# Query remainders and input normalisations moved from VectorE to GpSimd, one copy from a DMA to ScalarE, and the schedule's positions changed

**Profile.** One profiled execution on the slowest core, in us unless ns is written; L12 is line 12 of the kernel. 1 busy time (PEld: TensorE's weight loads), 2 busy tenths in 40 slices (PEclk: granted clock), 3 DMA queues, 4 the chain that ended last, 5 costly groups with the idle time before them and its releaser, 6 DMA issues. The chain is left out here.

```text
span 239.7 us, 3419 instructions; the slowest of 8 cores (236.6 to 239.7 us)
## 1 busy us (share of the span) xinstructions
PE 221.1 (92%) x1209; PEld 150.2 (63%) x1209; DVE 122.7 (51%) x207; ACT 110.1 (46%) x192; POOL 135.7 (57%) x124
## 2 busy tenths in 40 slices
PE   8969999998999919899999899999999999999994
PEld 2425544543553414358777688888888888888883
DVE  2798786866768780454179154431441243134304
ACT  3687786874689724530554233332433233333100
POOL 4225767974669954700465858566656755665220
PEclk9996799999999985999999999999999999999999
DMA  6366413475436000839997000000000000000004
GB/s 159 95 175 175 108 25 99 101 210 145 107 98 213 0 3 0 261 99 268 315 295 257 1 3 0 0 0 0 3 0 0 0 3 0 0 0 0 3 0 175
DMA packets 15624, 20.34 MB, mean 85 GB/s; under 512 B 2700, under 2 KB 8872, under 8 KB 15608
## 3 DMA queue, kind: packets, MB, share of 16 engines
q1 hardware_dynamic: 15608, 20.13, 28.9%
HBM read 13.68 MB, written 1.05 MB: 61 GB/s over the span
## 5 line engine op out<-in xcount | busy, mean ns | idle before, releaser
L672 DVE TENSOR_REDUCE negmax<-ps_s 128x1 fp32r<-128x512 f32 x64 | 42.2, 687 | 13.6 <-PE ps_s L849 13.0
L489 POOL TENSOR_TENSOR arena<-probs,arena 128x512 fp32r<-128x512 f32 x30 | 38.7, 1292 | 17.2 <-ACT arena L591 17.2
L591 ACT ACTIVATE arena<-probs 128x512 fp32r<-128x512 f32 x30 | 19.0, 634 | 55.6 <-PE ps_s L792 21.8
L561 ACT ACTIVATE probs<-ps_t 128x512 f32<-128x512 f32 x64 | 36.6, 595 | 16.6 <-PE ps_t L870 16.1
L849 PE MATMUL ps_s<-arena 96*128 96x512 f32 x64 | 32.2, 504 | 3.6 <-DVE negmax L672 2.2
L494 POOL TENSOR_TENSOR arena<-hv,arena 128x512 fp32r<-128x512 f32 x16 | 21.2, 1323 | 24.5 <-DVE arena L777 24.5
L471 POOL TENSOR_TENSOR sdn_raw<-probs 128x512 f32<-128x512 f32 x16 | 20.4, 1273 | 17.7 <-ACT probs L561 16.4
L870 PE MATMUL ps_t<-arena 97*128 97x512 f32 x64 | 28.3, 444 | 1.1 <-ACT arena L553 0.7
L849 PEld LDWEIGHTS ps_s<-arena 96*128 96x128 f32 x64 | 12.9, 202 | 18.1 <-issue 8.3
L790 PE MATMUL ps_t<-xt,arena 128*128 128x512 f32 (+1 forms) x64 | 23.6, 369 | 0.5 <-ACT hv L610 0.5
L790 PE MATMUL ps_s<-xt,arena 128*128 128x512 f32 (+1 forms) x64 | 23.4, 365 | 0.1
(11 more groups left out here) (158 smaller groups left out, 410.3 us busy)
## 6 DMA issues: line engine op xcount, KB each, us to landing
arena<-arena SPq DMA_DIRECT2D x82, 64.0 KB, 2.0
probs<-in_L_ffn_Wgate SPq DMA_DIRECT2D x5, 512.0 KB, 10.6
probs<-in_L_ffn_Wup SPq DMA_DIRECT2D x5, 512.0 KB, 11.6
probs<-in_L_ffn_Wdown SPq DMA_DIRECT2D x5, 512.0 KB, 12.0
xa<-in_x SPq DMA_DIRECT2D x4, 256.0 KB, 2.9
ct<-in_ctx SPq DMA_DIRECT2D x4, 256.0 KB, 4.3
sup_raw<-in_L_ffn_Ws_up SPq DMA_DIRECT2D x1, 1024.0 KB, 8.3
sdn_raw<-in_L_ffn_Ws_down SPq DMA_DIRECT2D x1, 1024.0 KB, 7.8
```

Source lines behind the costliest of these rows:

```text
L489: gp.tensor_tensor(shaped(w_slot(u)[:, 1, :], src), src, shaped(w_slot(u)[:, 0, :], src).bitcast(F32), ALU.subtract).then_inc(wlo_rdy, 1)
L561: nc.scalar.activation(probs[:, g % 2, h % HG, c, :], ps_t[c % 2][:], ACT.Exp).then_inc(t_free, 1)
L591: nc.scalar.activation(shaped(w_slot(u)[:, 0, :], src), src, ACT.Copy).then_inc(whi_rdy, 1)
L672: v.tensor_reduce(negmax[:, h % 2, c:c + 1], ps_s[c % 2][:], axis=AX.X, op=ALU.max, negate=True)\
```

**Starting point.**

| what | before |
|---|---|
| median of 3 runs | 241.5 us (240.87 to 241.6) |
| the profiled execution: its own time, span of its slowest core | 241.5 us, 239.7 us |
| spans of the 8 cores | 236.6 to 239.7 us |
| TensorE busy | 221.1 us (92%) |
| GpSimd busy | 135.7 us (57%) |
| VectorE busy | 122.7 us (51%) |
| ScalarE busy | 110.1 us (46%) |

**Task.**

```python
def attn(q, k, v):            # b=16, d=c=256, m=n=512, 8 heads of 32 rows
    qh = q.reshape(b * h, d // h, m)
    kh = k.reshape(b * h, d // h, -1)
    vh = v.reshape(b * h, c // h, -1)
    qk = jnp.einsum('bdm,bdn->bmn', qh, kh) * scale      # scale = 1/sqrt(32)
    sm = jax.nn.softmax(qk, axis=-1)
    return jnp.einsum('bmn,bcn->bcm', sm, vh).reshape(b, c, m)

def ffn(x):                   # 6 routed experts of width 256, shared width 512
    gate = xf @ Wg + bg
    w = ...                   # softmax over the 6 largest of 8 gates, routed part
    g = jnp.einsum('td,ndh->tnh', xf, Wgate) + bgate
    u = jnp.einsum('td,ndh->tnh', xf, Wup) + bup
    eo = jnp.einsum('tnh,nhd->tnd', silu(g) * u, Wdown) + bdown
    share = silu(xf @ Ws_up + bs_up) @ Ws_down + bs_down
    return jnp.einsum('tnd,tn->td', eo, w) + share

x = x + tanh(g_xattn[0]) * attn(layernorm(x), ctx, ctx)
x = x + tanh(g_ffn[0]) * ffn(layernorm(x))
```

**Patch.** Of the first group, the query remainders of heads 1 to 3 are subtracted by GpSimd (before by VectorE); head 0's stays on VectorE and reads the high part from `qst` where ScalarE put it. Head 0's key remainder is copied into its stack by ScalarE (before by a DMA). The input normalisations of groups 1 to 3 run on GpSimd (before on VectorE). The positions in `plan()` are new throughout, and the warm-up has 35 matmuls (before 28); of the 22 entries of `FILLS` 14 lie inside the 94 slots, as many as before.

```diff
--- before.py
+++ after.py
@@ -55,25 +55,25 @@
 SHIFT = 5
 PRESUM = 1
 
-TAILS = ((1, 0, 2, 2, 9, 12, 7, 9, 11, 12, 17, 19, 20, 21),
-         (1, 0, 3, 6, 8, 12, 3, 3, 10, 14, 18, 22, 28, 28),
-         (1, 5, 3, 6, 11, 11, 5, 5, 13, 14, 19, 21, 23, 25),
-         (3, 0, 5, 0, 1, 7, 5, 9, 12, 17, 18, 19, 19, 22))
-VALS_AT = (2, 23, 35, 64)
-STAT_AT = (10, 26)
-PREP_AT = (1, 24, 31)
-STACKS = (32, 3, 5, 6)
-SMALL = 28
-BIAS = 53
-ZERO = 72
-DERIVE = 84
-SPLITS = (54, 54, 56, 57, 61, 65)
-UP_FILL = (85, 92, 84, 83)
-WARM = 28
-FILLS = (0, 0, 1, 3, 3, 5, 5, 6, 8, 11, 13, 15, 17, 24)
-ROWS_AT = (4, 5)
-SMALL_LD = 8
-SUP_LD = 11
+TAILS = ((2, 0, 2, 4, 4, 10, 4, 11, 12, 14, 16, 18, 19, 22),
+         (2, 2, 2, 4, 7, 13, 4, 11, 13, 14, 16, 23, 31, 32),
+         (1, 1, 3, 2, 5, 16, 7, 9, 10, 16, 16, 27, 28, 30),
+         (1, 1, 2, 6, 14, 17, 6, 11, 15, 17, 22, 22, 22, 22))
+VALS_AT = (0, 29, 55, 60)
+STAT_AT = (8, 28)
+PREP_AT = (0, 24, 34)
+STACKS = (31, 4, 6, 8)
+SMALL = 27
+BIAS = 51
+ZERO = 77
+DERIVE = 87
+SPLITS = (55, 56, 56, 58, 64, 81)
+UP_FILL = (88, 93, 89, 92)
+WARM = 35
+FILLS = (33, 4, 4, 3, 32, 30, 0, 11, 77, 28, 12, 6, 14, 21, 146, 149, 228, 215, 207, 205, 214, 199)
+ROWS_AT = (4, 4)
+SMALL_LD = 7
+SUP_LD = 4
 EXP_LD = 16
 
 
@@ -266,6 +266,7 @@
         ln1_mv, ln1_rs, qn_rdy, qh_rdy, q_rdy, kh_rdy, k0_rdy, k_rdy = (
             sem(n) for n in ("ln1_mv", "ln1_rs", "qn_rdy", "qh_rdy", "q_rdy", "kh_rdy", "k0_rdy", "k_rdy"))
         stk0 = [sem(f"stk0_{j}") for j in range(HG)]
+        low_rdy = sem("low_rdy")
         stk_dma = [sem(f"stk_dma{j}") for j in range(HG)]
         stk = [sem(f"stk{h}") for h in range(NH)]
         s_full, nm_rdy = sem("s_full"), sem("nm_rdy")
@@ -284,8 +285,8 @@
         wb_full, wb_rdy = sem("wb_full"), sem("wb_rdy")
         o_full, o_rdy, stored = sem("o_full"), sem("o_rdy"), sem("stored")
         N_SMALL = 10
-        N_ENGINE = [5] + [3] * (HG - 1)
-        N_DMA = [1] + [3] * (HG - 1)
+        N_ENGINE = [6] + [2] * (HG - 1)
+        N_DMA = [0] + [3] * (HG - 1)
 
         def exp_raw(e):
 
@@ -345,16 +346,15 @@
                 sp.dma_start(kst[b][STACK:AUG].bitcast(F32), ones_row.unsqueeze(1).to_broadcast((1, HG, D)))\
                     .then_inc(ld_ones, 16)
             sp.wait_ge(k0_rdy, 1)
-            for j in range(HG):
+            for j in range(1, HG):
                 rows = slice(HR * j, HR * j + HR)
                 sp.dma_start(kst[0][2 * HR:STACK, j, :].bitcast(F32), prep[0][rows, KL, :].bitcast(F32))\
                     .then_inc(stk_dma[j], 16)
-                if j > 0:
-                    sp.dma_start(kst[0][HR:2 * HR, j, :].bitcast(F32), prep[0][rows, KH, :].bitcast(F32))\
-                        .then_inc(stk_dma[j], 16)
-                    sp.wait_ge(qh_rdy, 1)
-                    sp.dma_start(qst[0][2 * HR:STACK, j, :].bitcast(F32), prep[0][rows, QH, :].bitcast(F32))\
-                        .then_inc(stk_dma[j], 16)
+                sp.dma_start(kst[0][HR:2 * HR, j, :].bitcast(F32), prep[0][rows, KH, :].bitcast(F32))\
+                    .then_inc(stk_dma[j], 16)
+                sp.wait_ge(qh_rdy, 1)
+                sp.dma_start(qst[0][2 * HR:STACK, j, :].bitcast(F32), prep[0][rows, QH, :].bitcast(F32))\
+                    .then_inc(stk_dma[j], 16)
 
             def restack(g, j):
 
@@ -441,6 +441,7 @@
             gp.memset(wr[:], 0.0).then_inc(consts, 1)
 
             ev = 0
+            before = (consts, 1)
             for piece in seq:
                 kind = piece[0]
                 if kind == "stat1":
@@ -453,13 +454,30 @@
                         pool.wait_ge(kh_rdy, g + 1)
                         gp.tensor_tensor(to[:, KL, :], ct[:, g, :], to[:, KH, :].bitcast(F32), ALU.subtract)\
                             .then_inc(k_rdy, 1)
+                        before = (k_rdy, g)
                 elif kind == "prep":
                     g = piece[1]
                     to = prep[g % 2]
                     if g > 0:
-
+                        if g == 2:
+                            pool.wait_ge(stk0[HG - 1], N_ENGINE[HG - 1])
+                            pool.wait_ge(low_rdy, HG - 1)
+                        elif g == 3:
+                            pool.wait_ge(q_rdy, 2)
+                        pool.wait_ge(ln1_rs, g + 1)
+                        gp.tensor_scalar(normed(g)[:], xa[:, g, :], mv1[:, 0:1], rs1[:], ALU.subtract, ALU.mult)\
+                            .then_inc(qn_rdy, 1)
                         pool.wait_ge(qh_rdy, g + 1)
                         gp.tensor_tensor(to[:, QL, :], normed(g)[:], to[:, QH, :].bitcast(F32), ALU.subtract).then_inc(q_rdy, 1)
+                        before = (q_rdy, g)
+                elif kind == "stack" and piece[1] > 0:
+                    j = piece[1]
+                    rows = slice(HR * j, HR * j + HR)
+                    pool.wait_ge(*before)
+                    pool.wait_ge(qh_rdy, 1)
+                    gp.tensor_tensor(qst[0][HR:2 * HR, j, :], qn[rows, :], prep[0][rows, QH, :].bitcast(F32), ALU.subtract)\
+                        .then_inc(low_rdy, 1)
+                    pool.wait_ge(low_rdy, j)
                 elif kind == "presum":
 
                     h, c = piece[1:]
@@ -474,6 +492,7 @@
                         pool.wait_ge(pre_done, h * (NC - 2) + c - 1)
                         gp.tensor_tensor(presum[:, j, :], presum[:, j, :], probs[:, g % 2, j, c, :], ALU.add)\
                             .then_inc(pre_done, 1)
+                    before = (pre_done, h * (NC - 2) + c)
                 elif kind == "resid" and piece[1] < G - 1:
                     g = piece[1]
                     pool.wait_ge(y_done, g + 1)
@@ -518,10 +537,8 @@
                     j = piece[1]
                     rows = slice(HR * j, HR * j + HR)
                     if j > 0:
-                        nc.scalar.activation(kst[0][0:HR, j, :], ct[rows, 0, :], ACT.Copy).then_inc(stk0[j], 1)
-                    act.wait_ge(qn_rdy, 1)
-                    for q in ((0, 2) if j == 0 else (0,)):
-                        nc.scalar.activation(qst[0][HR * q:HR * q + HR, j, :], qn[rows, :], ACT.Copy).then_inc(stk0[j], 1)
+                        for dst, src in ((kst, ct[rows, 0, :]), (qst, qn[rows, :])):
+                            nc.scalar.activation(dst[0][0:HR, j, :], src, ACT.Copy).then_inc(stk0[j], 1)
                 elif kind == "init":
                     act.wait_ge(consts, 1)
                     nc.scalar.activation(ident_r[:], ident[:], ACT.Copy).then_inc(inits, 1)
@@ -534,7 +551,14 @@
                             .then_inc(zeros, 1)
                 elif kind == "prep":
                     g = piece[1]
+                    if g == 0:
+                        act.wait_ge(k0_rdy, 1)
+                        nc.scalar.activation(kst[0][2 * HR:STACK, 0, :], prep[0][0:HR, KL, :].bitcast(F32), ACT.Copy)\
+                            .then_inc(stk0[0], 1)
                     act.wait_ge(qn_rdy, g + 1)
+                    if g == 0:
+                        for q in (0, 2):
+                            nc.scalar.activation(qst[0][HR * q:HR * q + HR, 0, :], qn[0:HR, :], ACT.Copy).then_inc(stk0[0], 1)
                     nc.scalar.activation(prep[g % 2][:, QH, :], normed(g)[:], ACT.Copy).then_inc(qh_rdy, 1)
                 elif kind == "small":
                     act.wait_ge(ld_small, N_SMALL * 16)
@@ -643,27 +667,17 @@
                 if kind == "stat1":
                     g = piece[1]
                     dve.wait_ge(ld_x[g], 16)
+                    wait(dve, qn_rdy, g)
                     stats(xa[:, g, :], mv1, ve1, float(HR), ln1_mv)
-                    if g == 0:
-
-                        dve.wait_ge(kh_rdy, 1)
-                        v.tensor_tensor(prep[0][:, KL, :], ct[:, 0, :], prep[0][:, KH, :].bitcast(F32), ALU.subtract)\
-                            .then_inc(k0_rdy, 1)
-                elif kind == "prep":
-                    g = piece[1]
-                    if g == 2:
-                        dve.wait_ge(stk0[HG - 1], N_ENGINE[HG - 1])
-                    elif g == 3:
-                        dve.wait_ge(q_rdy, 2)
-                    dve.wait_ge(ln1_rs, g + 1)
-                    v.tensor_scalar(normed(g)[:], xa[:, g, :], mv1[:, 0:1], rs1[:], ALU.subtract, ALU.mult).then_inc(qn_rdy, 1)
-                elif kind == "stack":
-
-                    j = piece[1]
-                    rows = slice(HR * j, HR * j + HR)
-                    dve.wait_ge(qh_rdy, 1)
-                    v.tensor_tensor(qst[0][HR:2 * HR, j, :], qn[rows, :], prep[0][rows, QH, :].bitcast(F32), ALU.subtract)\
-                        .then_inc(stk0[j], 1)
+                elif kind == "prep" and piece[1] == 0:
+                    dve.wait_ge(kh_rdy, 1)
+                    v.tensor_tensor(prep[0][:, KL, :], ct[:, 0, :], prep[0][:, KH, :].bitcast(F32), ALU.subtract)\
+                        .then_inc(k0_rdy, 1)
+                    dve.wait_ge(ln1_rs, 1)
```

(7 more changed lines are left out.)

**Effect.** New time over old: 0.9878, so faster.

| what | before | after |
|---|---|---|
| median | 241.5 us (240.87 to 241.6, 3 runs) | 238.27 us (238.04 to 238.97, 4 runs) |
| ratio to the kernel before | | 0.9878 [0.9846, 0.9911] |
| profiled execution: own time, span of its slowest core | 241.5, 239.7 us | 238.04, 236.3 us |

What follows compares the result with a forecast made beforehand. The prediction took VectorE's held scaling at the attention's end to bound the kernel, through TensorE's wait and the low clock: 7.2 us won, less 1 us at the start, about 6 off, less a little for gaps: 235.8 us, range 233.2 to 239.5.

Steps and rivals of the forecast that it cites:

- the 4.8 us wait: End of the attention: TensorE waits 4.8 us for the last row maxima, queued behind VectorE's 6.83 us second-layernorm scaling.
- the low clock behind it: Stretch after that wait: at granted clock 0.59, work of about 3.5 us takes 6, so 2.4 us more are lost.
- 7.2 us were to be won: End of the attention: both losses, the 4.8 us wait and the 2.4 us at low clock, should go.
- The 107 us: Part after the attention: TensorE does almost all of it without a gap, so a shorter kernel must come from the attention.
- moves the scaling from slot 61 to 70: Group 1's second-layernorm scaling goes behind the last score of slot 63, so no row maximum waits if it is held.
- head 1's first score comes near 16.5 us instead of 14.3: Start: head 1's query remainder queues on GpSimd behind group 1's normalisation and remainder, about 1.3 us each.
- the longer warm-up delays the start: Start: seven more warm-up matmuls at 0.21 us delay the first score by up to 1.5 us.
- wins most of the late start back by head 3, leaving 1 us: Heads 1 to 3: VectorE loses three remainders and later two normalisations, winning back most of 2 us; 1 us stays.
- the forecast 5.7 us: Whole kernel: 7.2 - 1 = about 6 us off, less a little for new gaps in group 3's tail; 235.8 us predicted.

**Why the time fell, and why by half of what was predicted.**

The main cause of the measured 1.2% is that one VectorE instruction is no longer held up by GpSimd at the end of the attention, less a start that the same change made later. Before, VectorE's scaling for the second layernorm of group 1 took 6.8 us instead of 0.55, because GpSimd ran without a gap until 87.3 us; TensorE waited 4.8 us for the row maxima behind it, and its granted clock in 90 to 96 us was 0.59 to 0.98 on the eight cores. In the changed kernel the scaling takes 1.3 us and that wait is gone. On the median of the eight cores this wins 7.1 us behind head 14, where the kernel had been 4.9 us late.

In the kernel before, the places of the weight splits decide the hold. A split is a copy on ScalarE and a subtraction on GpSimd, and where such a subtraction stands between the two additions of a head, the gap of 0.14 us between them is gone. With the new positions of the splits alone in the kernel before, the scaling took 3.2 us, the wait fell to 1.1 us and the time to 235.5 us, ratio 0.977. The remainder of the change therefore costs about 1% (0.9878 against 0.9772). In the changed kernel the splits are not what frees the scaling: with the old positions it was short too (1.1 us), and the kernel still took 240.9 us, ratio 1.000. There the late start used up what the freed scaling won, and TensorE waited longer for ScalarE's exponentials (2.3 us instead of 1.2) ahead of a stretch with the clock below 0.8 on four of the eight cores.

Point by point, what the prediction said:

- That the scaling, the 4.8 us wait and the low clock behind it bound the kernel there, and that 7.2 us were to be won: right in size. From head 14 to the end of the span the changed kernel gains 7.7 us on core 3 (4.1 behind to 3.6 ahead) and 7.1 us on the median of the eight cores. The 107 us that the prediction gives the part behind the attention is misread, as that part's first matmul stands at 106.2 us of a span of 239.7; the sum does not use it.
- That the change moves the scaling from slot 61 to 70, behind the last score: wrong. It goes to slot 62; the prediction read the entry of the transposition that follows it. And the reason would not have held: with the scaling at slot 70 in the kernel before, it was held for 4.0 us there too, TensorE waited 4.9 us for it instead of for the row maxima, and the time fell by 0.4% only. There, as in the kernel before, the hold ended with GpSimd's run of instructions, and not by the later place in VectorE's list. That the 7.2 us were won all the same is luck as far as this step goes.
- That head 1's first score comes near 16.5 us instead of 14.3: nearly, it came at 16.6 to 17.2 us. Group 1's normalisation, which on GpSimd stands ahead of head 1's remainder, was sized at 1.3 us by a subtraction of the same shape and takes 2.08 us. The Trainium skill, "GPSIMD Engine Reference", section "4.1 Engine selection", calls one-input operations there roughly line-rate and two-input ones about twice as slow as VectorE; here the one-input scaling took 2.08 us against VectorE's 0.54, and the two-input subtraction 1.27 against 0.69, so the measurement differs on the first and agrees on the second.
- That the longer warm-up delays the start: without effect. With 28 matmuls instead of 35 the kernel took 238.3 us as well, since head 1 then waited 4.6 us for GpSimd instead of 2.8 (slowest cores).
- That VectorE, relieved, wins most of the late start back by head 3, leaving 1 us: wrong, and this is the step that made the forecast 5.7 us where 3.2 came. On the median of the eight cores the start's loss was 2.7 us at head 0's last row maximum, 3.8 at heads 4 and 8 and 4.9 at head 14 (on core 3 it was 2.8, 2.9, 3.0 and 4.1); so 7.1 us won leave 2.2 us of the median core's span. The kernel's time fell by 1 us more because its slowest core, 1.7 us above the median before, lies 0.5 us above it after. TensorE, idle for 2.8 to 3.5 us before head 1, then ran at a granted clock of 0.50, its lower level, on all eight cores from 18 to 24 us. Filling that gap with matmuls on zeros raised the clock to 0.84 to 1.00 and shortened the median core's span by 1.3 us, so the clock is a part of the loss. Putting group 1's normalisation behind the remainders of heads 1 and 2 started head 1 at 13.5 us and shortened the median core's span by 2.8 us; the kernel's time, which the slowest core sets, showed no sure gain (ratio 0.987), as one core of the eight then lagged in every run.

Left open: why in the changed kernel the scaling is short (1.1 us) with the old splits as well, where GpSimd's run shows no gap; what the loss between heads 8 and 14 comes from; and what the exchange of work between VectorE and GpSimd does by itself, as it was not run alone, nor were the other new positions.

**What to carry to other kernels.**

Where an instruction on VectorE takes many times its usual length, look at what GpSimd ran meanwhile: if the long one ends right behind GpSimd's first gap, make a gap (move GpSimd work that nobody needs yet) before moving the held instruction, as the hold follows it. Two instructions of which the second needs the first's result left such a gap here, and work put between them closed it. Work moved to an idle engine is priced by that engine's own row for the same operation, and by who stands behind it in its queue at that moment. A change of many positions can hold one that pays and several that cost; run the parts alone.

**What the runs showed of the hardware that was not expected.**

A fast VectorE instruction was held over six GpSimd instructions in a row (6.83 us, on all eight cores 6.83 to 6.88), and gaps of 0.14 to 0.15 us between two GpSimd instructions were enough to let it in. In the two kernels and in the three runs that moved the scaling or the splits it ended 0.27 to 0.30 us behind the end of a GpSimd instruction, on every core. In one of these five no gap is to be seen there; instead the GpSimd instruction that came next took 1.39 to 1.42 us and not 1.28. GpSimd's `tensor_scalar` with two operations on 128x512 took 2.08 us, longer than its `tensor_tensor` of the same size (1.27 us). The typical core and the slowest can part: with group 1's normalisation later, the median core's span fell by 2.8 us and the kernel's time hardly.
